# Cross-attention with a neighbour graph: one conversion moved to VectorE, tile counts read later, strips divided anew, the last result made earlier

## The diff under test

ScalarE no longer converts load 2 of the next batch between the result's high half and its turned copy; VectorE does it behind the scaled result. VectorE reads the tile counts behind that conversion, no longer ahead of the result, and makes the result's low half ahead of the third neighbour step's difference, no longer behind it. TensorE reads the tile counts at the end of `finish`, behind the Wo products, no longer at its start. The shares of the strip parts change, the first from 34 to 40 units. In the last batch VectorE makes the result ahead of the third neighbour step, as in the others, no longer behind the fourth.

```diff
--- before.py
+++ after.py
@@ -145,7 +145,7 @@
         work = ([(k, i) for k in range(2) for i in range(LAST_LOAD)] + [(k, i) for k in range(2) for i in range(LAST_LOAD, TILES)]
                 + [(k, i) for k in range(2, KC) for i in range(TILES)])
         cost = [KC - k for k, i in work]
-        SHARES = (34, 12, 6, 8, 12, 8, 12, 8, 12, 8)
+        SHARES = (40, 8, 6, 4, 12, 8, 14, 8, 12, 8)
         parts = [[] for _ in SHARES]
         for j, (k, i) in enumerate(work):
             middle = (sum(cost[:j]) * 2 + cost[j]) * sum(SHARES)
@@ -683,8 +683,6 @@
                 if not first:
                     sc.wait_ge(rows_turned, b * 2)
                 sc.activation(ctxn_rows[:, 0, :], ctxn32, ACT.Copy).then_inc(rows_hi_ready, 1)
-                if not last:
-                    convert(b + 1, range(2, LOADS - 1))
                 if not first:
                     sc.wait_ge(o_done, b)
                 for part, ready in enumerate((ctxn_hi_ready, ctxn_ready)):
@@ -708,13 +706,13 @@
 
         @block.vector
         def _(v):
-            def convert(c):
+            def convert(c, loads):
 
                 v.wait_ge(strip_done, c * KC)
-                for o in range(2):
+                for o in loads:
                     i = first_chunk(o)
                     v.wait_ge(ctx_landed[o], (c + 1) * ctx_landings(o))
-                    v.tensor_copy(ctx_hi[:, i:i + QC, :], landing(c, o)).then_inc(early_hi_ready, 1)
+                    v.tensor_copy(ctx_hi[:, i:i + QC, :], landing(c, o)).then_inc(early_hi_ready if o < 2 else late_hi_ready, 1)
 
             def first_rests(o):
 
@@ -912,7 +910,7 @@
                     if k == 2 and not first:
                         query_rests_diag(b)
                     if k == BLOCKS - 1 and not last:
-                        convert(b + 1)
+                        convert(b + 1, range(2))
                     if not first:
                         graph_add(b - 1, k)
 
@@ -947,17 +945,15 @@
                     v.wait_ge(adjT_done, b * KC)
                 v.wait_ge(sq_ready, b + 1)
                 for at in range(KC if last else KC - 1):
-                    if at == RESULT_AT and not last:
-
-                        tiles = tiles_of(v, b + 1)
+                    if at == RESULT_AT:
+
                         result()
+                        if not last:
+                            convert(b + 1, (2,))
+                            tiles = tiles_of(v, b + 1)
+                        result_rests()
                     near_difference(b, at)
-                    if at == RESULT_AT and not last:
-                        result_rests()
                     near_marks(b, at)
-                if last:
-                    result()
-                    result_rests()
                 v.wait_ge(o_done, b + 1)
                 v.wait_ge(xr_ready, b + 1)
 
@@ -1323,7 +1319,6 @@
 
             def finish(b, last_batch):
 
-                tiles = None if last_batch else tiles_of(pe, b + 1)
                 for e in range(2):
                     pe.wait_ge(pv_ready, b * 2 + e + 1)
                     for t in range(KC):
@@ -1358,7 +1353,7 @@
                     for t in range(KC):
                         last = nc.tensor.matmul(psS[1][0:L, :], ctxn[pc][:, t, :], wT[3][pw][:, t, :], start=i + t == 0, stop=i == 2 and t == KC - 1)
                 last.then_inc(o_done, 1)
-                return tiles
+                return None if last_batch else tiles_of(pe, b + 1)
 
             attend(0, True, False, tiles_of(pe, 0))
             with pe.Fori(1, B - 1) as c:
```

## The computation

```python
Q = (x @ Wq.T + bq).reshape(B, L, NH, HD)          # K, V from ctx in the same way
scores = einsum('blhd,bvhd->bhlv', Q, K) / sqrt(HD)
attn = softmax(where(mask != 0, scores, -inf))
h = layernorm(x + einsum('bhlv,bvhd->blhd', attn, V).reshape(B, L, H) @ Wo.T + bo) * g + b
sq = sum(ctx * ctx, axis=1)                        # ctx: (B, 1444, 512), columns are the points
d2 = sq[:, :, None] + sq[:, None, :] - 2 * einsum('bdn,bdm->bnm', ctx, ctx)
idx = top_k(-d2, 8)
points = h
for i in range(4):
    p = leaky_relu(points)
    c, gn = w_center[i] @ p, sum over k of w_neighbor[i] @ p[:, idx[:, k]]
    points = (c + gn) / 9 + points
```

## The kernel as it stood

| | us |
|---|---|
| time, median of 3 runs (lowest, highest) | 571.88 (571.83, 572.1) |
| the profiled execution: its own time | 570.04 |
| its span in the profile | 568.2 |
| TensorE busy in it | 512.9 (90%) |
| VectorE busy | 393.0 (69%) |
| ScalarE busy | 238.0 (42%) |
| GpSimd busy | 213.2 (38%) |

### Profiler output for the unedited kernel

How to read it: one execution, slowest core, us unless ns; L and a number is a source line. 1 busy time by engine, 2 the same in 40 slices (tenths; PEclk the granted TensorE clock), 3 DMA queues, 4 the chain that set the end, 5 groups by cost and what they waited for, 6 DMA issues and landing times.

```text
span 568.2 us, 14802 instructions
## 1 busy us (share of the span) xinstructions
PE 512.9 (90%) x5384; PEld 377.4 (66%) x5385; DVE 393.0 (69%) x851; ACT 238.0 (42%) x445; POOL 213.2 (38%) x297
## 2 busy tenths in 40 slices
PE   5598888999899999899989998999899999999866
PEld 1387766667688677675767576757675777767655
DVE  4757764876777765377677768775878587864844
ACT  3345547322765126652165226512561256322621
POOL 7000027803760011672277317731774076201000
PEclk9799989999999999999999999999999999999989
DMA  8950003220312000303030303130213021000000
GB/s 252 331 144 3 1 2 109 62 81 16 110 36 104 0 0 14 108 29 111 0 121 30 111 0 98 53 111 0 90 61 111 0 84 55 1 0 16 1 1 15
DMA packets 18659, 35.08 MB, mean 62 GB/s; under 512 B 1660, under 2 KB 1760, under 8 KB 18636
## 3 DMA queue, kind: packets, MB, share of 16 engines
q1 hardware_dynamic: 18636, 34.78, 19.1%
HBM read 33.14 MB, written 1.64 MB: 61 GB/s over the span
## 4 chain that ended last, share of the span: by engine, by line
PE 69%; DVE 14%; issue 9%; ACT 4%; DMA 1%; SPq 1%; DVEq 0%; POOLq 0%; ACTq 0%; POOL 0%
PE psS L1098 9%; PE psK L1098 8%; PE psB L1079 7%; PE psK L1210 6%; PE psA L1067 5%; PE psK L1219 4%; PE psS L1306 4%; PE psS L1359 3%; DVE tile_max L887 3%; PE psK L1318 3%; DVE q_two_lo L830 3%; PE psS L1310 2%; ACT ctx_hi L543 2%; DVE lre L793 2%; PE psS L1240 2%
## 5 line engine op out<-in xcount | busy, mean ns | idle before, releaser
L448 POOL TENSOR_TENSOR ctx_lo<-ctx,ctx_hi 128x256 f16<-128x256 f32 x168 | 116.6, 729 | 25.6 <-ACT ctx_hi L543 25.6
L504 POOL TENSOR_TENSOR diag<-strip,ident_half 128x128 f32<-128x128 f32 x32 | 17.7, 555 | 167.6 <-ACT strip L568 167.6
L576 ACT ACTIVATE u_hi<-psA 128x400 f16<-128x400 f32 x28 | 14.1, 503 | 107.3 <-PE psA L1067 107.3
L1098 PE MATMUL psK<-ctx_hi 128*128 128x256 f16 (+1 forms) x165 | 53.3, 323 | 0.1
L1098 PE MATMUL psK<-ctx_hi,ctx_lo 128*128 128x256 f16 (+1 forms) x165 | 53.2, 322 | 0.0
L1098 PE MATMUL psK<-ctx_lo,ctx_hi 128*128 128x256 f16 (+1 forms) x165 | 53.1, 322 | 0.0
L671 ACT ACTIVATE probs<-psS,mask_cur 128x400 f32<-128x400 f32 x72 | 39.9, 594 | 12.9 <-PE psS L1310 12.9
L1098 PE MATMUL psS<-ctx_hi 128*128 128x128 f16 (+1 forms) x176 | 44.2, 273 | 0.0
L1098 PE MATMUL psS<-ctx_hi,ctx_lo 128*128 128x128 f16 (+1 forms) x176 | 44.2, 272 | 0.0
L1098 PE MATMUL psS<-ctx_lo,ctx_hi 128*128 128x128 f16 (+1 forms) x176 | 44.2, 272 | 0.0
L887 DVE TENSOR_REDUCE tile_max<-psS 100x4 f32<-100x512 f32 x48 | 30.9, 686 | 18.2 <-PE psS L1240 17.8
(11 more groups left out here) (290 smaller groups left out, 1356.4 us busy)
## 6 DMA issues: line engine op xcount, KB each, us to landing
ctx<-in_ctx SPq DMA_DIRECT2D x23, 768.0 KB, 4.6
ctx<-in_ctx SPq DMA_DIRECT2D x7, 512.0 KB
xq<-in_x SPq DMA_DIRECT2D x8, 200.0 KB
xr<-in_x SPq DMA_DIRECT2D x8, 200.0 KB
out<-pts SPq DMA_DIRECT2D x8, 200.0 KB
ctx<-in_ctx SPq DMA_DIRECT2D x21, 72.0 KB
k_stash<-in_L_xattn_Wq SPq DMA_DIRECT2D x1, 1024.0 KB, 10.1
k_stash<-in_L_xattn_Wk SPq DMA_DIRECT2D x1, 1024.0 KB, 12.3
```

The lines of the kernel that those rows point to most:

```text
L448: piece = pool.tensor_tensor(ctx_lo[0:rows, i + t, cols], landing(c, o)[0:rows, t, cols], ctx_hi[0:rows, i + t, cols], ALU.subtract)
L1098: last = nc.tensor.matmul(strip_banks[k % 2][:, 0:D - k * P], left[:, c, k * P:k * P + P], right[:, c, k * P:D], start=i + j == 0, stop=False)
```

## Forecast, written ahead of the run

Between batches the kernel was taken as bound by a chain across TensorE, VectorE and ScalarE, not a full engine. From 571.9 us, 7.0 gained in seven batches and 2.6 lost in the last gave 567.5 us, between 563.5 and 571.5.

## Measured

The kernel needs nearly the same time, 0.34% more.

| | before | changed |
|---|---|---|
| time, median of 12 runs (us) | 571.29 | 572.71 |
| lowest and highest (us) | 569.04, 574.12 | 572.18, 574.67 |
| ratio to before, 95% interval | | 1.0034 (1.0018 to 1.0049) |
| span of the profiled execution (us) | 568.2 | 572.4 |

The kernel became 0.34% slower, about 1.9 us, where 4.4 us less was forecast. The two profiled executions differ by more, 4.2 us, so the parts are read from the two traces and their sizes checked by the ratios of the experiments.

A forecast was written before the change was run, and what follows sets the result against it.

The forecast's parts named there:

- The read moved away from the result: TensorE ahead of the turned result, seven batches: of 1.58 us idle time, about 1.2 us a batch comes back.
- The read behind the Wo products: TensorE before the next batch: read takes some 1.6 us, four products (1.07 us) hide only part, 1.0 us given back.
- The forecast's own way to the other side: Nothing of the read hidden, VectorE's read and conversion delay low half and z: batches gain nothing, 574.5 us; slower 0.10.
- The conversion of load 2 on VectorE costs little: Ahead of the Wo products: 0.8 us a batch gained; VectorE has 1.53 us idle before z, so little cost.
- The new division of the strips counts zero: Strip parts: one short idle time removed, a similar one put ahead of the first neighbour product; zero.
- The last batch loses 2.6 us: Last batch: two neighbour steps behind the result, 6.0 less 3.4 us of z's wait, so z and end 2.6 us later.

## Afterwards

### Why the forecast of a faster kernel was wrong

The forecast was 567.5 us, 7.0 us gained in seven batches and 2.6 us lost in the last. Measured were 572.71 us, 0.34% above the kernel before. The main cause is the new place of TensorE's read of the tile counts: with that read alone put back ahead of the turned result, everything else as changed, the kernel took 567.91 us, 0.9954 of the time before (0.9941 to 0.9968), 4.6 us less than the changed one. The forecast had counted this move as 0.2 us gained a batch, 1.4 us in seven. That is a difference of 6.0 us, and the forecast (4.4 us less) and the ratio (1.9 us more) lie 6.3 us apart. By the traces the 4.6 us are some 0.3 us in each of the seven batches, some 0.75 us more in two of them, and 0.85 us in the strips behind.

- **The read moved away from the result: 1.2 us gained a batch. Right.** The idle time of 1.58 us ahead of the turned result vanished; last probability products to first turned product fell from 3.16 to 1.64 us in a middle batch, and the products that turn the scaled result's high half follow 0.37 us less closely, which leaves 1.15 us.
- **The read behind the Wo products: 1.0 us given back, part of it hidden. This is the step that failed.** The forecast let four products (1.07 us) hide part of the read, so it took TensorE's sequencer, which issues the engine's instructions and makes the read, as free behind the last four Wo products. It wasn't: the loop entry, the waits and the addresses of the next transposes were issued there already, from 357.3 us on. In the changed kernel the read starts at 357.3 us, and the loop entry comes at 358.8 us. First Wo product to first transpose grew from 2.81 to 3.97 us, and from there to the first key product from 1.08 to 1.40 us: 1.48 us given back, as much as the read takes (1.5 us) and more than the 1.15 us won. The forecast's own way to the other side had named this, that nothing of the read is hidden behind the products.
- **The conversion of load 2 on VectorE costs little. Right in most batches, wrong in two.** From the turned high half to the first Wo product a batch took 1.77 us and now 0.93 us, the 0.8 us of the forecast, and with the conversion back on ScalarE the kernel took 577.15 us, 4.4 us or 0.6 us a batch more than the changed one. But in two batches the earlier result brought VectorE to the conversion before the load had landed; it waited 1.18 and 1.23 us for it, the result's low half waited behind it, and the stretch from the Wo products to the transposes took 4.7 us in place of 3.97. With the read put back this wait vanished, which is part of the 4.6 us. In the forecast, cheap meant that VectorE had idle time ahead of z; when the load lands wasn't looked at. Together the stretches between attention and the next key products gained 1.8 us, not 7.0.
- **The new division of the strips counts zero. Too kind.** It exchanged 6.1 us of TensorE's idle time for 7.4 us over the kernel. The exchange was right where VectorE is late (15.93 to 15.77 us), but the batches with two and three live tiles had no idle time to give away and took 15.0 us before and 15.7 to 15.8 us after. With the old division the kernel took 1.0 us less (1.0017 against 1.0034; the two intervals overlap, so the size is rough; the strips alone became 0.98 us shorter by the trace). Of the 1.3 us that the strips lost, 0.85 us came back with the read put back: two strips behind a wait for load 2 had been late as well.
- **The last batch loses 2.6 us. Right in its mechanism, and 2.25 us in size; the clock was missing.** Two neighbour steps stood behind the result and ahead of z; they took 5.85 us there, where the forecast read 6.2 us and counted 6.0. From z to the end the profiled execution of the changed kernel took 0.91 us more than that of the one before, with a granted clock of 0.56 against 0.78 between 546 and 551 us. Three other kernels with the same last batch took 25.11, 25.13 and 26.13 us there, against 25.19 us before the change, so this 0.9 us isn't shown to come from the order. With fillers that keep the clock up, result ahead and result behind took 570.91 and 569.15 us. Without them, putting the old order back gained nothing (573.05 us): in its profiled execution the Wo products ran at half clock, 1.9 us for four, and z waited for them. With the result ahead, slow Wo products are hidden, since z waits for VectorE (9.30 us to z with the clock held or not). That this holds for the other executions is argued from the clock of the whole kernel alone, 0.976 to 0.982 in ten of the 12, and 0.985 and 0.991 in the two that took 569.79 and 568.4 us.

The sum by the two traces: -1.8 between the batches, +1.3 in the strips, +2.25 to z and +0.9 behind it, +2.7 us, against +1.9 us by the ratio. The rest is within what executions of one kernel differ by (572.18 to 574.67 us for the changed one).

What stays open is when the clock falls in the last batch. The kernel before and the changed one with the old order have the same instructions from the last batch's first turned product on, yet in the one profiled execution of each it fell to half some 13 us and some 3 us behind that product. The Trainium skill, TensorE: Matmul & The Clock Gate, "What's actually happening", says that the window in which the chip looks at TensorE's activity is free-running and doesn't reset when a kernel starts. The two of 12 executions with the old order that came out at 568.4 and 569.79 us agree with that. Why the other ten agreed with one another stays open; no run tested it.

### What to carry to other kernels

Time behind a large product is free for the engine's sequencer only if nothing else is issued there: look at the sequencer's records (loop entry, waits, addresses) at that place before a register read is moved into it, and leave the read where the engine has to wait anyway. A step that becomes earlier takes over waits that were hidden, such as a load's landing, so the batches have to be looked at one by one and not only the typical one. Work that fills a wait in one stage, as the neighbour steps did in the last batch, should stay there unless it is known to fit behind something else. Where the clock falls differs between executions and kernels, so a difference of about 1 us at the end of two traces isn't yet a price of the edit.

### What the runs showed of the hardware

- The two reads of a table entry into registers took TensorE's sequencer 1.5 us (357.3 to 358.8 us), though each load itself is 0.30 us. They ran beside products that had been issued.
- TensorE's granted clock at the end of the kernel decides over some 1.5 us: the changed kernel took 572.71 us, and with 37 products of zeros in its waits 570.91 us (ratios 1.0034 and 1.0007, whose intervals overlap), although it does more. At a granted clock of 0.50 four 512-column products took 1.91 us in place of 1.03 us.
- What an edit is worth can depend on the clock: the old order in the last batch was worth 2.0 us with fillers that held the clock at 1.00, and nothing without them (573.05 against 572.71 us).
